# Attention stage of an adaptive-norm block: q, k and h1 finished in PSUM, biases added by TensorE, column sums by VectorE

### Which function is being tuned?

```python
mod = (silu(c) @ wmod).reshape(1, 6, 1, 512)
sa, ca, ga, sb, cb, gb = (mod[:, j] for j in range(6))
ga, gb = (sign(g) * maximum(abs(g), 0.25) for g in (ga, gb))      # sign(0) is +1
h = layernorm(x) * (1 + ca) + sa
q, k, v = split(h @ Wqkv + bqkv)                                  # 16 heads of 32
# linear attention with decay, chunk by chunk, one state S per head:
#   o = ((q @ k.T) * decay_mask) @ v + (q * q_decay) @ S
#   S = block_decay * S + (k * k_decay).T @ v
x = x + ga * (o @ Wout + bout)
h = layernorm(x) * (1 + cb) + sb
gate, up = h @ Wg.T, h @ Wu.T                                     # weights from 4-bit codes and scales
x = x + gb * ((gelu_tanh(gate) * up) @ Wd.T)
```

### Which lines change?

- q, k and the modulated h1 are no longer copied to SBUF: ScalarE writes them back into their PSUM tile, and the high and low halves are cut from there. A bank comes free when the low half is done.
- The decayed q is made by VectorE from the PSUM tile, for two chunks at once; GpSimd no longer makes it.
- The v bias and the output bias, each split into two f16 halves, enter by one more matmul per tile. ScalarE reads v out; GpSimd no longer adds the output bias.
- All six pieces of `wmod` are summed by VectorE (`mod_sum`), and `mod_columns` multiplies the sums by a column of ones, in 4 matmuls instead of 16.
- The LN1 transposes move behind the projections in a slot, the LN2 transposes ahead of the scores, and the steps that go with them move too.

```diff
         ht1_all = sb("ht1", [P, GC * D])
-        ht1 = [ht1_all[:, c * D:(c + 1) * D] for c in range(GC)]
+        ht1 = [ht1_all[:, c * D:(c + 1) * D] for c in range(2)]
         wf = ht1_all[:, :]
+        qd_odd = sb("qd_odd", [P, KT * UT])
+        qd = [v.rearrange("p (g t) -> p g t", g=KT) for v in (ht1_all[:, 2 * D:4 * D], qd_odd[:, :])]
         ht2_all = sb("ht2", [P, 2 * D])
...
             def load_wmod(j):
-                wait(sp, *((col_mm, 0), (col_mm, 0), (col_mm, 1), (col_mm, 2), (colsum_done, 1), (col_mm, 3))[j])
+                wait(sp, colsum_done, j - 1)
                 sp.dma_start(wm_in[j % 2], wm[:, :, MODS.index(PIECES[j]), :]).then_inc(in_wmod[j % 2], 16)
...
-            def add_bias(m):
-
-                pool.wait_ge(norm1_done, m + 1)
-                TT(xrow(m), xrow(m), bga, ALU.add).then_inc(xb_done, 1)
-
             def token_sums(m):
...
                 TT(m3, m3, ge.unsqueeze(1).to_broadcast([P, KT, C]), ALU.mult).then_inc(mask_done, 1)
-
-            def decayed_q(n):
-
-                pool.wait_ge(qk_lo, n // 2 * 8 + KT)
-                wait(pool, av_mm, n)
-                hi, lo = (qT[:, j, :, n % GC * C:(n % GC + 1) * C] for j in range(2))
-                chained(TT(qd[:, :].rearrange("p (g i) -> p g i", g=KT), hi, lo, ALU.add))
-                TT(qd[:, :], qd[:, :], qdec[:, :], ALU.mult).then_inc(qd_done, 1)
...
                     ln2_rstd(n - 1)
-                if n < NCH - 1:
-                    decayed_q(n + 1)
-                for m in ((0, 1, 2), (3, 4, 5), (6, 7))[n] if n < 3 else (n + 5,):
-                    if m < NCH:
-                        add_bias(m)
                 if odd and 0 <= pre < GU:
...
                     cols = slice(k * C, (k + 1) * C)
-                    ins = nc.scalar.activation(ht1[c][:, cols], B[5][:, cols], ACT.Identity,
+                    ins = nc.scalar.activation(B[5][:, cols], B[5][:, cols], ACT.Identity,
                                                bias=mcol[:, 0, 0, k:k + 1], scale=mcol[:, 0, 1, k:k + 1])
...
             def qk_out(v, i):
...
                 act.wait_ge(qk_mm, v * 8 + i + 1)
-                wait(act, qk_lo, v * 8 + i - 3)
-                nc.scalar.activation(qk_f[i % 4], B[i % 4][:, 0:UT], ACT.Identity, bias=bqk[:, i:i + 1],
+                tile = B[i % 4][:, 0:UT]
+                nc.scalar.activation(tile, tile, ACT.Identity, bias=bqk[:, i:i + 1],
                                      scale=1.0 / W_SCALE).then_inc(qk_done, 1)
                 act.wait_ge(qk_done, v * 8 + i + 1)
-                nc.scalar.copy((qT, kT)[i // KT][:, 0, i % KT, v % 2 * UT:(v % 2 + 1) * UT], qk_f[i % 4]).then_inc(qk_hi, 1)
+                nc.scalar.copy((qT, kT)[i // KT][:, 0, i % KT, v % 2 * UT:(v % 2 + 1) * UT], tile).then_inc(qk_hi, 1)
+
+            def v_out(n):
+
+                act.wait_ge(v_mm, n + 1)
+                nc.scalar.activation(vv[:, n % GC, :], B[n % 2], ACT.Copy, scale=1.0 / W_SCALE).then_inc(v_done, 1)
...
             mod_rows(0)
+            v_out(0)
+            v_out(1)
...
                         nc.scalar.copy(wo_hl[:, 0, k, :], wo_in[:, k, :]).then_inc(wo_hi, 1)
+                if 4 <= n + 3 < NCH:
+                    modulate1(n + 3)
                 if n > 1:
...
                 att_hi(n)
-                if n + 4 < NCH:
-                    modulate1(n + 4)
                 if n < NCH - 2:
...
                         qk_out(n // 2 + 1, i)
-                if n == 3:
+                if n % 2 == 1 and n < NCH - 2:
+                    v_out(n + 1)
+                    v_out(n + 2)
+                if n == 4:
                     mod_rows(1)
...
                     if first and j == 0:
-                        act.wait_ge(xb_done, NCH)
+                        act.wait_ge(wo_mm, NCH)
                         unit_hi(0, UNITS - 1, wa)
...
             def mod_sum(j):
...
                 dve.wait_ge(in_wmod[j % 2], 16 * (j // 2 + 1))
-                w, t = wm_in[j % 2], colsum[j // 5]
+                wait(dve, col_mm, (0, 0, 1, 2, 2, 3)[j])
+                wait(dve, mod_mm, (0, 0, 0, 0, 1, 1)[j])
+                w, t = wm_in[j % 2], colsum[j % 2]
                 link0(V.tensor_scalar(t, w[:, 0, :], sil[:, 0:1], None, ALU.mult))
...
                 dve.wait_ge(rstd1_done, m + 1 if m > 3 else m // 2 * 2 + 2)
-                V.tensor_scalar(ht1[i], xrow(m), mv4[:, 2 * i:2 * i + 1], rs4[:, i:i + 1],
+                if m > 1:
+                    dve.wait_ge(*((lt_first, KT) if m < 4 else (lt_done[0], m - 3)))
+                V.tensor_scalar(ht1[m % 2], xrow(m), mv4[:, 2 * i:2 * i + 1], rs4[:, i:i + 1],
                                 ALU.subtract, ALU.mult).then_inc(norm1_done, 1)
...
                 hi, lo = (h1_hl[:, j, :, c * C:(c + 1) * C] for j in range(2))
-                V.tensor_tensor(lo, ht1[c].rearrange("p (k t) -> p k t", k=KT), hi,
+                V.tensor_tensor(lo, B[5].rearrange("p (k t) -> p k t", k=KT), hi,
                                 ALU.subtract).then_inc(hlo_done[0], 1)
...
                 dstT = (qT, kT)[i // KT]
-                V.tensor_tensor(dstT[:, 1, i % KT, cols], qk_f[i % 4], dstT[:, 0, i % KT, cols],
+                tile = B[i % 4][:, 0:UT]
+                if i < KT:
+                    V.tensor_tensor(qd[v % 2][:, i, :].rearrange("p (c t) -> p c t", c=2),
+                                    tile.rearrange("p (c t) -> p c t", c=2),
+                                    qdec[:, i * C:(i + 1) * C].unsqueeze(1).to_broadcast([P, 2, C]),
+                                    ALU.mult).then_inc(qd_done, 1)
+                V.tensor_tensor(dstT[:, 1, i % KT, cols], tile, dstT[:, 0, i % KT, cols],
                                 ALU.subtract).then_inc(qk_lo, 1)
...
             def residual(n):
...
                 dve.wait_ge(wo_mm, n + 1)
-                dve.wait_ge(xb_done, n + 1)
                 V.scalar_tensor_tensor(xrow(n), B[4], 1.0 / (W_SCALE * ATT_SCALE), xrow(n), ALU.mult,
...
             normalise1(1)
+            mod_sum(0)
+            mod_sum(1)
             wq_split(0, range(2))
...
                 dve.wait_ge(hhi_first, k + 1)
-                V.tensor_tensor(h1_hl[:, 1, k, 0:UT], ht1_all[:, k * D:k * D + UT], h1_hl[:, 0, k, 0:UT],
+                V.tensor_tensor(h1_hl[:, 1, k, 0:UT], B[k][:, 0:UT], h1_hl[:, 0, k, 0:UT],
                                 ALU.subtract).then_inc(hlo_first, 1)
...
             split_qk(0, 7)
+            dve.wait_ge(in_rows, 32)
+            link0(V.tensor_scalar(bv16[:, :], bv_bc, W_SCALE, None, ALU.mult))
+            V.scalar_tensor_tensor(bv16[64:P, :], bv_bc[64:P, :], W_SCALE, bv16[64:P, :], ALU.mult,
+                                   ALU.subtract).then_inc(bv_done, 1)
             normalise1(4)
-            dve.wait_ge(exp_done, 6 + R)
-            dve.wait_ge(mask_done, R)
-            dve.wait_ge(in_rows, 32)
             dve.wait_ge(mod_row, 1)
-            guard(ga_bc, gt[0], gt[1])
-            dve.wait_ge(gates_done, 1)
-            V.tensor_tensor(bga[:, :], bga[:, :], ga_bc[:, :], ALU.mult).then_inc(gates_done, 1)
-            v_out(0)
-            v_out(1)
+            guard(ga_bc, ht2[0], ht2[1])
...
                 dve.wait_ge(sc_mm, n + 1)
-                dve.wait_ge(qk_lo, qk_tiles_before(n))
+                if n == 0:
+                    dve.wait_ge(mask_done, R)
                 V.tensor_tensor(pr[:, :], low_banks, mask[:, :], ALU.mult).then_inc(pr_done, 1)
+                if 4 <= n + 3 < NCH:
+                    lo1(n + 3)
                 if n == 0:
+                    dve.wait_ge(gates_done, 1)
                     dve.wait_ge(in_wout, 16)
...
                                                ALU.mult).then_inc(wo_f, 1)
+                    V.tensor_tensor(bga, bga, ga_bc, ALU.mult).then_inc(gates_done, 1)
+                    dve.wait_ge(gates_done, 2)
+                    dve.wait_ge(wo_f, KT)
+                    link0(V.tensor_scalar(bias16, bga, W_SCALE * ATT_SCALE, None, ALU.mult))
+                    V.scalar_tensor_tensor(bias16[64:P, :], bga[64:P, :], W_SCALE * ATT_SCALE, bias16[64:P, :], ALU.mult,
+                                           ALU.subtract).then_inc(bias_done, 1)
                 if n + 5 < NCH:
...
                 att_lo(n)
-                if n == 4:
+                if n == 5:
                     dve.wait_ge(mod_row, 2)
...
                     lo2(n - 2)
-                if n + 4 < NCH:
-                    lo1(n + 4)
-                if n == 2:
-                    mod_sum(5)
                 if n < NCH - 2:
...
                         split_qk(v, i)
+                if n in (0, 1, 3):
+                    mod_sum((3, 4, 0, 5)[n])
+                if even == 0 and 0 <= pre <= GU:
+                    pre_decode(pre)
                 if n == 1:
                     columns(1)
-                if even == 0 and 0 <= pre <= GU:
-                    pre_decode(pre)
-                if n < NCH - 2 and n % 2 == 1:
```

(126 more changed lines are left out.)

### What did one profiled run look like?

One profiled execution on the slowest core, in us unless ns is written; L12 is line 12 of the kernel. 1 busy time (PEld: TensorE's weight loads), 2 busy tenths in 40 slices (PEclk: granted clock), 3 DMA queues, 4 the chain that ended last, 5 costly groups with the idle time before them and its releaser, 6 DMA issues.

```text
span 1248.7 us, 26943 instructions
## 1 busy us (share of the span) xinstructions
PE 1205.8 (97%) x10718; PEld 884.3 (71%) x10718; DVE 945.6 (76%) x1349; ACT 593.8 (48%) x1083; POOL 414.4 (33%) x447
## 2 busy tenths in 40 slices
PE   6799989999899999999999999999999999999998
PEld 5577666566677777777777777777777777777775
DVE  4867888888688857876885788588668867885555
ACT  3544555554455444454544455354445444554433
POOL 2374477665434204411520242044105302520000
PEclk9888999999999999999999999999999999999999
DMA  9310101113111101100110011011101100100001
GB/s 330 126 35 2 36 20 46 49 48 125 60 30 40 35 1 34 43 25 18 34 34 19 21 48 34 1 35 35 35 18 34 34 17 18 44 7 1 35 34 67
DMA packets 26655, 53.24 MB, mean 43 GB/s; under 512 B 2496, under 2 KB 4544, under 8 KB 26304
## 3 DMA queue, kind: packets, MB, share of 16 engines
q1 hardware_dynamic: 26560, 51.93, 12.6%
HBM read 44.06 MB, written 7.86 MB: 42 GB/s over the span
## 4 chain that ended last, share of the span: by engine, by line
PE 84%; DVE 9%; POOL 3%; ACT 2%; issue 1%; DMA 1%; SPq 0%; POOLq 0%; ACTq 0%; DVEq 0%
PE banks L1274 46%; PE banks L1092 11%; PE banks L1093 11%; PE banks L1094 11%; PE banks L1079 2%; DVE wb L839 1%; DVE ht L812 1%; PE banks L1084 1%; DVE h L825 1%; DVE wa L819 1%; ACT hc L563 1%; PE banks L1214 1%; PE banks L1208 1%; DVE wb L868 1%; DMA h<-wmod 1%
## 5 line engine op out<-in xcount | busy, mean ns | idle before, releaser
L1274 PE MATMUL banks<-h,wa 128*128 (+1 forms) x2688 | 299.0, 273 | 3.2 <-DVE mp L1038 3.2
L1274 PE MATMUL banks<-h,wb 128*128 (+1 forms) x2688 | 298.8, 273 | 0.5 <-issue 0.5
L1274 PEld LDWEIGHTS banks<-h,wa 128*128 128x128 f16 x2688 | 262.9, 98 | 40.8 <-DVE mp L1038 3.5
L1274 PEld LDWEIGHTS banks<-h,wb 128*128 128x128 f16 x2688 | 262.7, 98 | 38.4 <-issue 1.4
L1026 DVE TENSOR_TENSOR banks<-banks,mp 128x512 f32<-128x512 f32 x64 | 44.7, 698 | 165.3 <-ACT mp L704 165.3
L1042 DVE TENSOR_TENSOR mp<-mp 128x512 f16<-128x512 f32 x128 | 152.7, 1219 | 3.6 <-ACT mp L730 0.3
L455 POOL TENSOR_TENSOR wb<-ht,wb 128x896 f16<-128x896 f32 (+1 forms) x48 | 85.0, 1792 | 137.7 <-ACT wb L619 137.7
L401 POOL TENSOR_TENSOR ht<-ht 128x256 f32<-128x256 f32 x28 | 20.3, 725 | 306.4 <-DVE ht L882 306.4
L713 ACT ACTIVATE mp<-banks 128x512 f32<-128x512 f32 x128 | 70.8, 597 | 100.7 <-DVE banks L1028 100.7
L1031 DVE SCALAR_TENSOR_TENSOR mp<-mp,banks 128x512 f32<-128x512 f32 x128 | 82.3, 684 | 46.4 <-ACT mp L713 46.4
L455 POOL TENSOR_TENSOR wa<-ht,wa 128x896 f16<-128x896 f32 (+1 forms) x40 | 69.2, 1749 | 104.0 <-ACT wa L619 104.0
(11 more groups left out here) (158 smaller groups left out, 1968.1 us busy)
## 6 DMA issues: line engine op xcount, KB each, us to landing
stage<-codes SPq DMA_DIRECT2D x48, 256.0 KB
stage<-scales SPq DMA_DIRECT2D x48, 256.0 KB
h<-wmod SPq DMA_DIRECT2D x6, 1024.0 KB, 7.4
xs<-x SPq DMA_DIRECT2D x8, 512.0 KB, 8.0
out<-xs SPq DMA_DIRECT2D x16, 256.0 KB, 2.2
wa<-w SPq DMA_DIRECT2D x1, 3584.0 KB, 13.0
h<-wqkv SPq DMA_DIRECT2D x3, 1024.0 KB, 11.0
w<-wb SPq DMA_DIRECT2D x4, 448.0 KB, 3.0
```

The costliest lines, as they stand in the source:

```text
L1274: ins = T_.matmul(out_, w[ws], h[hs], start=start and m == 0 and th == 0 and k == 0, stop=False, skip_group_check=True)
```

### What were the times without the change?

| | |
|---|---|
| median of the runs | 1252.5 us |
| the profiled execution | 1250.54 us, span 1248.7 us |
| mean granted TensorE clock | 0.989 |
| TensorE matmul busy | 1205.8 us (97%) |
| VectorE busy | 945.6 us (76%) |
| ScalarE busy | 593.8 us (48%) |
| GpSimd busy | 414.4 us (33%) |
| granted clock, 50 to 80 us and 80 to 105 us | 0.72 and 0.86 |
| TensorE busy from 105 to 355 us (250 us) | 231.0 us |
| VectorE busy from 105 to 355 us | 212.1 us |

### What happened to the run time?

The edit saved 1.0% of the run time.

The changed kernel takes 1239.39 us (median; 1236.41 to 1241.06) where the kernel before took 1252.51 us: 13.1 us less, a ratio of 0.9898 with a 95% interval of 0.9874 to 0.9921. The profiled execution took 1241.06 us, with a span of 1239.3 us and a mean granted clock of 0.990.

A forecast was written before the change was run, and what follows sets the result against it. The prediction took TensorE to bound the kernel nearly everywhere. Its terms, 6 + 5 + 2 + 6 + 3 - 7 - 2 = 13 us gained, were taken as 16 us with the clock, giving 1236 us, range 1221 to 1250 us.

The forecast's parts named there:

- credit for the clock: Stretch at a granted clock of 0.72: if it shortens, some more gain, 3 us, taking 13 us to 16 us.
- the v read-out: Attention slots: TensorE's 9.8 us of waits for VectorE's v read-out mostly go, as ScalarE reads v; 6 us gained.
- less work on GpSimd: Attention slots: less GpSimd work and fewer waits for it may return another 3 us.
- the column matmuls: Start and first slots: a quarter as many matmuls after VectorE's sums; 6 us gained at the start, 5 and 2 in slots.
- Bias matmuls: On TensorE: 32 added matmuls of 512 columns, about 0.22 us each, cost 7 us in all.
- Longer hold of the banks: Projections wait for the low half, one step later, and VectorE takes the decayed q; no more than 2 us lost.
- the strongest way to the other side: In 14 slots, longer bank holds make TensorE wait 1.5 us each, 21 us: 1258 us; slower by over 0.3% had chance 0.08.

### Why was the prediction right, and which of its terms were not?

The prediction was 1236 us (1221 to 1250), from a sum of 13 us gained and 3 us of credit for the clock; the kernel takes 1239.39 us, and the gain was 13.1 us. The total was right, its parts were not: that 13 us were counted and 13.1 us measured is luck, as terms that were too large made up for one that was too small.

- **Main cause.** The gain comes from VectorE's instructions that work from SBUF alone, above all those with two inputs there, which had been held up beside instructions of GpSimd. With GpSimd's q and bias work taken out of the kernel before and nothing put in its place, the kernel took 1235.47 us, 17.2 us less, and the mean 128x256 split of q and k (VectorE's subtraction that makes the low half) went from 716 to 426 ns. The mean hides two kinds: 50 of the 64 splits had taken about 418 ns all along, and 14 took 0.8 to 2.1 us, each ending 0.28 us after the GpSimd instruction that ran beside it. Five of these stood beside the bias additions themselves. The eight longest stood beside 128x896 instructions that stay in every version; they met the splits because the q and bias work ran ahead of them. From the masked product of slot 2 (VectorE's step right after the scores) to that of slot 14, TensorE's waits of 9.7 us for ScalarE's copy of q and k, which had waited for late splits, and of 4.4 us for the v read-out fell to nothing, and that stretch went from 204.5 to 188.5 us. In the changed kernel the split takes 415 ns. The prediction counted less work on GpSimd as "perhaps another 3 us in the slots": that is the term that was mis-sized most.
- **Two remedies for one cause.** The change both lightens GpSimd and moves an input of the splits into PSUM. In the changed kernel, with GpSimd's former load put back alone the time was 1237.38 us; with q and k copied to SBUF again alone it was 1242.94 us; with both undone, TensorE still waiting for the low half before it reused a bank, it was 1257.23 us, and the split took 683 ns. The first keeps all of the gain and the second most of it; without both the gain is gone.
- **The same by the Trainium skill.** The Trainium skill says under "SBUF — State Buffer", Who interferes with whom, that a VectorE instruction with two SBUF inputs contends with a GpSimd instruction that reads SBUF, and one with at most one SBUF input does not, outside the two-port modes. The traces agree: in the kernel before the split took 716 ns in the mean with both inputs in SBUF, and 416 ns when q and k alone were moved to PSUM and GpSimd kept all its work.
- **Start right, first slots too much.** The prediction counted 13 us for the column matmuls (6 at the start, 5 and 2 in the first slots) and 6 us for the v read-out, most of it ahead of slot 2. The first projection did start 6.2 us earlier (19.5 us after 25.7 us), but the masked product of slot 0 came only 3.6 us earlier and that of slot 2 only 4.6 us. With the column sums alone the kernel before took 1249.0 us, 3.6 us less. Between the first projection and slot 0 TensorE now waits for VectorE: 4.1 us for the third chunk as LN1 normalises it, 2.6 us for the sum behind the first gate, 2.4 us for the v bias. (The 11.8 us for the first sums, ahead of the projection, mostly replace 8.2 us for a transfer.) A shorter matmul on the path was replaced by a longer queue on the engine that feeds it.
- **The v read-out: in part the wrong reason.** The prediction gave its 6 us to ScalarE's reading of v. With GpSimd's q and bias work taken out and VectorE still reading v, the seven waits in the slots, 4.4 us, were gone as well; the one of 5.5 us ahead of slot 0 stayed.
- **Bias matmuls: right.** Counted as 7 us; without them the changed kernel takes 1232.95 us, 6.4 us less.
- **Longer hold of the banks: the size depends on the rest.** The prediction allowed 2 us, and gave as the strongest way to the other side 1.5 us in each of 14 slots and 1258 us. In the kernel before, q and k finished in PSUM and nothing else did just that: 1259.99 us, with 18.2 us of TensorE's waits for splits. The kernel before already had 9.7 us of waits for ScalarE's copy of q and k and 1.3 us for a split there, which the prediction did not count. In the changed kernel the waits for splits are 6.9 us, so the longer hold shows no cost beside what it replaced. Part of the way from 18.2 to 6.9 us is the order: with the LN1 steps moved as well, so that the low half of h1 no longer stands ahead of the splits, the kernel with q and k in PSUM went from 1259.99 to 1250.48 us and its waits to 14.4 us. GpSimd's load is not the rest, as the changed kernel with that load put back has 3.3 us of these waits; which other part of the change it is was not tried.
- **The clock: a gain is not shown.** The prediction took 3 us more for a shorter low stretch. That stretch moved and did not go away: before, the granted clock was 1.00 from 25 to 50 us, 0.72 from 50 to 80 us and 0.86 from 80 to 105 us; after, it was 0.80, 0.84 and 0.99. What this gave back in time was not measured by itself.

As a balance: 17.2 us from the light GpSimd, plus 3.6 us from the column sums, less 6.4 us for the bias matmuls is 14.4 us; measured were 13.1 us. The sum leaves out the decayed q that VectorE now makes, v on ScalarE and the new order, for which no run gives a time in the changed kernel; the 1.3 us between the two figures lie within what such sums of separate runs can say.

### What carries over to other kernels?

When the mean of an instruction lies well above the median of the same shape (716 and 418 ns here), look at what the other engines do beside the long ones before counting its work: taking work off GpSimd sped up VectorE, and through it TensorE. An operand moved to PSUM buys the same freedom, but the bank is then held until the last reader is through, so that reader has to come early in its engine's order. Count what a shorter matmul needs ahead of it on the engine that feeds it.

### What did the runs show of the hardware beyond expectation?

GpSimd's load could be added without a cost that shows: 46 operations of 128x512 put back in the attention slots of the changed kernel, where q and k lie in PSUM, left the split at 415 ns and the kernel at 1237.38 us. Which instruction of VectorE one of GpSimd's meets counts for more than GpSimd's busy time: in the kernel before, 128x896 instructions that no version removes held eight splits to 2.1 us, and once the q and bias work ahead of them was gone they held none. In one slot of the changed kernel, VectorE's and GpSimd's timeline shows them beside two other instructions that work from SBUF:

```profile
168.41 3.91 POOL L416 TENSOR_TENSOR h<-h,wb 128x896 f16<-128x896 f32 x2
168.48 2.10 DVE L810 TENSOR_SCALAR ht<-xs,small 128x512 f32<-128x512 f32 x1 [0.72 <-POOL small L385]
...
171.10 2.17 DVE L823 TENSOR_TENSOR h<-hc,h 128x896 f16<-128x896 f32 x1
```

With the load put back, the pair ran later in the same slot, and the two took 1.25 and 1.32 us beside operations of the added load:

```profile
170.39 1.04 POOL L467 TENSOR_TENSOR wa<-qdec 128x512 f32<-128x512 f32 x1
170.46 1.25 DVE L818 TENSOR_SCALAR ht<-xs,small 128x512 f32<-128x512 f32 x1 [1.12 <-POOL small L385]
...
172.23 1.32 DVE L831 TENSOR_TENSOR h<-hc,h 128x896 f16<-128x896 f32 x1
172.68 1.77 POOL L471 TENSOR_TENSOR wa<-qdec 128x512 f32<-128x512 f32 x1
174.53 3.73 POOL L416 TENSOR_TENSOR h<-h,wb 128x896 f16<-128x896 f32 x2
```

Over all slots this came to little: the mean of the first of the two rose from 984 to 1165 ns, and that of the second fell from 1376 to 1263 ns. The stretch from slot 2 to slot 14 was then 193.6 us after 197.5 us, and TensorE's waits for splits in it were 0.5 us after 4.4 us; why these fell is not shown.
